# Self products on row halves, means scattered ready multiplied, one row ring for both tail passes, two program ends out

**Trace summary.** The page is one execution under the profiler, slowest core; times in us unless marked ns, Lnnn a source line. Parts: engine busy times, 40 slices in busy tenths (PEclk is TensorE's granted clock), DMA queues, the critical chain, the costliest instruction groups (busy, mean ns, idle before and its releaser), DMA issues. The chain is left out here.

```text
span 2469.4 us, 26539 instructions
## 1 busy us (share of the span) xinstructions
PE 1721.6 (70%) x6804; PEld 892.3 (36%) x6804; DVE 1627.5 (66%) x2533; ACT 877.4 (36%) x1480; POOL 1551.8 (63%) x1463
## 2 busy tenths in 40 slices
PE   2405769999929999189993888934667575662955
PEld 1304653333303333033331334412334265552645
DVE  7945669999857777256665555526777566661865
ACT  3402236666500000188882000003545443330433
POOL 7757777777506777577760477767777477776000
PEclk9557989999959999599997899967888766755988
DMA  5557973333415453133331566616565344321947
GB/s 204 196 97 271 371 275 103 111 107 110 95 53 164 151 154 108 34 83 98 94 96 39 182 191 185 186 57 213 170 203 193 104 157 177 136 75 33 401 176 255
DMA packets 202496, 377.19 MB, mean 153 GB/s; under 512 B 61442, under 2 KB 117642, under 8 KB 202238
## 3 DMA queue, kind: packets, MB, share of 16 engines
q1 hardware_dynamic: 130110, 271.46, 32.4%
q0 software_dynamic: 46704, 52.62, 8.8%
q10 hardware_dynamic: 25552, 51.63, 6.2%
HBM read 242.73 MB, written 138.60 MB: 154 GB/s over the span
## 5 line engine op out<-in xcount | busy, mean ns | idle before, releaser
L1588 POOL DMA_INDIRECT table_dy<-gv_out,sidx x200 | 197.0, 985 | 161.4 <-DVE gv_out L1521 98.7
L1588 POOL DMA_INDIRECT table_x<-gv_out,sidx x200 | 197.0, 985 | 150.8 <-ACT gv_out L1570 95.8
L1588 POOL DMA_INDIRECT table_mean<-en_out,sidx x200 | 229.9, 1150 | 95.5 <-issue 59.2
L1836 POOL DMA_INDIRECT en_changes<-table_dy,gidx x200 | 224.6, 1123 | 75.5 <-issue 61.8
L938 POOL DMA_INDIRECT gs_rows<-table_x,gidx x200 | 206.2, 1031 | 77.2 <-issue 59.6
L911 POOL DMA_INDIRECT edge_channels<-in_x,gidx x200 | 198.6, 993 | 75.0 <-issue 68.7
L911 POOL DMA_INDIRECT edge_channels<-table_x,gidx x200 | 199.4, 997 | 61.0 <-issue 61.0
L1456 PE MATMUL bank<-gv_weighted,wout 128*64 128x512 f32 x400 | 204.3, 635 | 28.8 <-DVE gv_weighted L1497 27.0
L1065 PE MATMUL bank<-edge_channels,wself 128*128 128x512 f32 x400 | 198.8, 620 | 26.0 <-DVE gl_self L1214 21.6
L1073 PE MATMUL bank<-gl_difference,wedge 80*128 80x512 f32 x400 | 198.2, 618 | 0.0
L1758 ACT ACTIVATE en_node_hidden<-bank,AB 128x384 f32<-128x384 f32 x66 | 43.9, 665 | 423.3 <-PE bank L1728 422.1
(11 more groups left out here) (281 smaller groups left out, 4049.1 us busy)
## 6 DMA issues: line engine op xcount, KB each, us to landing
gv_alpha<-alpha_row SPq DMA_DIRECT2D x400, 128.0 KB
h_sum<-in_x SPq DMA_DIRECT2D x13, 960.0 KB, 4.8
table_x<-h_out ACTq DMA_DIRECT2D x13, 960.0 KB, 3.7
gb_sums<-in_x SPq DMA_DIRECT2D x13, 960.0 KB, 5.9
gb_rows<-table_x ACTq DMA_DIRECT2D x13, 960.0 KB
table_xt<-gb_sums SPq DMA_DIRECT2D x13, 960.0 KB
table_x<-gb_next ACTq DMA_DIRECT2D x13, 960.0 KB, 12.5
en_node_sum<-table_xt SPq DMA_DIRECT2D x13, 960.0 KB, 4.9
```

What stands on the lines that cost most here:

```text
L1588: pool.indirect_dma_start(table[:, :], bass.IndirectOffsetOnAxis(ap=m["sidx"][:, t:t + 1], axis=0), OE[k][:, j, :], None, bounds_check=N - ...
L1836: pool.indirect_dma_start(G[p % RING][:, j, :], None, m["DY"][:, :], bass.IndirectOffsetOnAxis(ap=m["gidx"][:, t, 0:1], axis=0)).then_inc( ...
```

**Starting point.**

| what | us |
|---|---|
| median of 3 runs (lowest, highest) | 2469.63 (2461.29, 2469.92) |
| the profiled execution's own time | 2471.1 |
| its span | 2469.4 |
| TensorE busy | 1721.6 (70%) |
| VectorE busy | 1627.5 (66%) |
| GpSimd busy | 1551.8 (63%) |
| ScalarE busy | 877.4 (36%) |
| first logits, to about | 683 |
| second logits, about | 1036 to 1317 |
| tail, first pass, about | 2285 to 2358 |
| tail, second pass, about | 2370 to 2462 |

**Reference program.**

```python
# 50000 nodes of 64 channels; 25000 edges, sorted by dst; 4 heads
h = relu(layernorm(x))
for i in range(2):                                   # two GATv2 blocks, self loops on every node
    h = relu(graph_norm(h))                          # over all nodes, per channel
    xl, xr, ee = h @ Wl[i], h @ Wr[i], ea @ We[i]
    f = leaky_relu(xl[src] + xr[dst] + ee, 0.2)
    alpha = segment_softmax(einsum('ehc,hc->eh', f, att[i]), dst)
    h = segment_sum(xl[src] * alpha, dst).mean(heads) + bias[i]
x = x + (h + residual)
h = relu(layernorm(x))
m = mlp_a(concat([h[src], edge_attr_64]))            # per edge; its last step is @ W2a + b2a
mean = segment_mean(m, dst)                          # 0 for nodes without edges
z = concat([h, mean]) @ W1b + b1b                    # W1b's lower half meets the mean
return x + (relu(batchnorm(z)) @ W2b + b2b)
```

**Change tried.**

- Logits: `wself` holds Wr + Wl on both halves of its rows. The product for the first 128 outputs reads `HD` on partitions 0 to 63, that for the other 128 reads the chunk on 64 to 127. Both now wait for the second hide of ScalarE.
- The two attention blocks become one program, the edge network and the tail another; `meet` (a drain and a semaphore wait) stands where the ends were. GpSimd clears the early semaphores between two of its stages.
- `w2a` is multiplied by W1b's lower half in the setup, so the scattered means are the products already. The first tail pass only transposes them.
- Both tail passes share a ring of five row buffers, filled by one sequence of loads; eight PSUM banks rotate in each, and the outputs have three buffers.

```diff
-            t for ...: w["wself"] is cleared; (w["wself"][C:P, :], a["Wr"][b]) is loaded
+            (w["wself"][0:C, :], a["Wr"][b]), (w["wself"][C:P, :], a["Wr"][b]) are loaded
...
-            step(nc.vector.tensor_tensor(wself[C:P, :], wself[C:P, :], wl2[C:P, b, :], ALU.add))
+            step(nc.vector.tensor_tensor(wself[:, :], wself[:, :], wl2[:, b, :], ALU.add))
...
+        nc.vector.tensor_copy(turned[:, :], bank[0:C, 16:16 + C + 1]).then_inc(lifted, 1)
+        dve.wait_ge(joined, 1)
+        step(nc.vector.tensor_copy(m["w2a"][:, 0:C], bank[0:C + 1, 128:128 + C]))
...
             def project_self(i):
-                pe.wait_ge(hidden, 2 * i + 1)
-                if back:
-                    pe.wait_ge(sourced, i + 1)
-                for f in range(2):
-                    if i >= 2:
-                        pe.wait_ge(apart, 2 * (i - 2) + f + 1)
-                    nc.tensor.matmul(z_bank[i % 2][f][:, :], m["wself"][:, f * P:(f + 1) * P], chunk(i),
+                pe.wait_ge(hidden, 2 * i + 2)
+                if i >= 2:
+                    pe.wait_ge(apart, 2 * (i - 1))
+                for f, of in enumerate((HD[i % 2][:, :], chunk(i, slice(C, P)))):
+                    nc.tensor.matmul(z_bank[i % 2][f][:, :], m["wself"][f * C:(f + 1) * C, f * P:(f + 1) * P], of,
                                      start=True, stop=False, skip_group_check=True).then_inc(zs, 1)
...
                 if i >= 2:
                     act.wait_ge(differed, i - 1)
+                    act.wait_ge(zs, 2 * (i - 1))
                 nc.scalar.activation(HD[i % 2][:, :], of[C:P, :], ACT.Relu, ...
...
                 gat_values(nc, block, held, m, 0, m["T"][1])
-            m.update(weights[1])
-            with ExitStack() as w, programs(nc) as (block, held):
-                gather_sources(nc, block, held, m, w)
+                meet(nc, held, "values0", block.sync, block.tensor, block.scalar, block.vector, block.gpsimd)
+                m.update(weights[1])
+                with ExitStack() as w:
+                    gather_sources(nc, block, held, m, w)
...
-        with ExitStack() as w, programs(nc) as (block, held):
-            edge_network(nc, block, held, a, m, w)
-        with ExitStack() as w, programs(nc) as (block, held):
+        with programs(nc) as (block, held):
+            with ExitStack() as w:
+                edge_network(nc, block, held, a, m, w)
+            meet(nc, held, "means", block.sync, block.tensor, block.scalar, block.vector, block.gpsimd)
+            with ExitStack() as w:
+                node_rows(nc, held, m, w)
...
+    @block.sync                                      # node_hidden: the loads of both passes
+    def _(sp):
+        for n in range(2 * STEPS):
+            s, k = n % STEPS, n % TAIL_RING
+            p, t = (TAIL, 1) if s == NSUP else (P, SUP)
+            if TAIL_RING <= n < TAIL_RING + STEPS:
+                sp.wait_ge(turned, min(NB * (n - TAIL_RING + 1), UNITS))
+            if n >= TAIL_RING + STEPS:
+                sp.wait_ge(used, n - TAIL_RING - STEPS + 1)
+            sp.dma_start(X[k][0:p, 0:t, :], rows_of(m["MEAN"] if n < STEPS else m["XA"], s)).then_inc(loaded[k], 16)
+            if n < STEPS:
...
+                sp.dma_start(ZN[0:p, at], m["ZB"][0:p, at]).then_inc(fetched[s], 16)
...
-                nc.tensor.matmul(banks[4 + u % 4][0:p, 0:w], m["w1m"][0:p, 0:p], MC[u % 4][0:p, 0:w], start=True, stop=True
-                                 ).then_inc(z, 1)
-                nc.scalar.activation(MC[u % 4][0:p, 0:w], banks[u % 4][0:p, 0:w], ACT.Copy).then_inc(means, 1)
-                nc.vector.tensor_tensor(ZN[0:p, u * W:u * W + w], banks[4 + u % 4][0:p, 0:w], ZN[0:p, u * W:u * W + w],
+            nc.vector.tensor_tensor(ZN[0:p, u * W:u * W + w], banks[u % 8][0:p, 0:w], ZN[0:p, u * W:u * W + w],
                                     ALU.add).then_inc(summed, 1)
...
+            bias(0)                                  # node_out, VectorE
+            for s in range(STEPS):
+                if s + 1 < STEPS:
+                    bias(s + 1)
+                if s >= RING:
+                    dve.wait_ge(stored[s % RING], 16 * (s // RING))
...
+                dve.wait_ge(out, units(s)[-1] + 1)
+                dve.sem_inc(used, 1)
```

More of the change, by code:

```diff
@@ L53 @@
 PARTS, LANE = 3, 32
+TAIL_RING = 5
 def grid_view(table):
@@ L134, in build @@
             m.update(weights[0])
-            with ExitStack() as w, programs(nc) as (block, held):
+            with programs(nc) as (block, held):
                 gather_edges(nc, block, held, a, m)
+                early = ExitStack()
+                all_met, = sems(held, nc, "softmax0", "met")
                 with ExitStack() as parts:
[L138 to L142, removed]
+                    setup_scratch(nc, block, early, a, m, parts)
+                    setup_edges(nc, block, early, m, parts)
+                    gat_weights(nc, block, early, m, weights, parts)
+                meet(nc, early, "setup", block.sync, block.tensor, block.scalar, block.vector)
+                norm_coefficients(nc, block, early, m, "gn0", m["AB"], a["gn_weight"][0:1, :], a["gn_bias"][0:1, :],
                                   a["gn_mean_scale"][0:1, :])
-                meet(nc, held, "norm0", block.tensor, block.scalar, block.vector)
-                gat_base(nc, block, held, a, m)
-                meet(nc, held, "base0", block.sync, block.tensor, block.scalar, block.vector)
+                meet(nc, early, "norm0", block.tensor, block.scalar, block.vector)
+                gat_base(nc, block, early, a, m)
+                m["met"] = meet(nc, held, "base0", block.sync, block.tensor, block.scalar, block.vector)
                 gat_logits(nc, block, held, a, m, 0, m["DY"], weights[1]["biasb"])
@@ L163, in build @@
-        with ExitStack() as w, programs(nc) as (block, held):
-            edge_network(nc, block, held, a, m, w)
[L165 to L171, removed]
+                @block.gpsimd
@@ new lines, in _ @@
+                def _(pool):
+                    pool.wait_ge(m["met"], 4)
+                    early.close()
+                meet(nc, all_met, "softmax0", block.sync, block.tensor, block.scalar, block.vector, block.gpsimd)
+                gat_values(nc, block, held, m, 0, m["T"][1])
+                meet(nc, held, "values0", block.sync, block.tensor, block.scalar, block.vector, block.gpsimd)
+                m.update(weights[1])
+                with ExitStack() as w:
+                    gather_sources(nc, block, held, m, w)
+                    norm_coefficients(nc, block, held, m, "gn1", m["AB"], a["gn_weight"][1:2, :], a["gn_bias"][1:2, :],
+                                      a["gn_mean_scale"][1:2, :], shift=a["gat_bias"][0:1, :], marked=True)
+                    meet(nc, held, "norm1", block.sync, block.tensor, block.scalar, block.vector)
+                    gat_logits(nc, block, held, a, m, 1, m["MEAN"], None)
+                    meet(nc, held, "logits1", block.sync, block.tensor, block.scalar, block.vector)
+                    gat_softmax(nc, block, held, m, 1)
+                    meet(nc, held, "softmax1", block.sync, block.tensor, block.scalar, block.vector, block.gpsimd)
+                    gat_values(nc, block, held, m, 1, m["DY"])
@@ new lines, in build @@
+        with programs(nc) as (block, held):
+            with ExitStack() as w:
[3 more added lines that the diff above has]
+                node_rows(nc, held, m, w)
+                node_hidden(nc, block, held, m)
+                meet(nc, held, "nodes", block.tensor, block.scalar, block.vector)
+                norm_coefficients(nc, block, held, m, "bn2", m["AB"], a["g2"], a["be2"], None)
+                meet(nc, held, "norm_nodes", block.tensor, block.scalar, block.vector)
+                node_out(nc, block, held, m, out)
@@ L183, in meet @@
 def meet(nc, held, name, *engines):
-    met, = sems(held, nc, name, "met")
+    met = sems(held, nc, name, "met")[0] if isinstance(held, ExitStack) else held
     for engine in engines:
@@ L192, in _ @@
             eng.wait_ge(met, len(engines))
+    return met
 def sems(held, nc, stage, *names):
@@ L276, in _ @@
         for w in weights:
-            for t in (w["wself"][:, :], w["att"][:, :, :], w["wmean"][:, :], w["linear"][:, :], w["lin0"][:, :]):
+            for t in (w["att"][:, :, :], w["wmean"][:, :], w["linear"][:, :], w["lin0"][:, :]):
                 nc.gpsimd.memset(t, 0.0).then_inc(zeroed, 1)
@@ L296, in setup_loads @@
     for b, w in enumerate(weights):
-        loads += [(w["wself"][C:P, :], a["Wr"][b]), (w["wedge"][0:C, :], a["Wl"][b]), (w["wedge"][C:C + DE, :], a["We"][b]),
+        loads += [(w["wself"][0:C, :], a["Wr"][b]), (w["wself"][C:P, :], a["Wr"][b]), (w["wedge"][0:C, :], a["Wl"][b]), (w["wedge"][C:C + DE, :], a["We"][b]),
                   (w["biasb"][:, :], a["gat_bias"][b, :].partition_broadcast(P))]
@@ L723, in _ @@
                                         start=True, stop=True)
```

(203 more changed lines are left out.)

30 lines of the change are left out of this document (12 added, 18 removed).

**Effect.** Run time went down by 1.0%.

| | before | after |
|---|---|---|
| median, us (lowest to highest, 4 runs each) | 2469.78 (2461.29 to 2471.10) | 2443.70 (2438.78 to 2449.43) |
| ratio, 95% interval | 1 | 0.9897 (0.9876 to 0.9917) |
| span of the profiled execution, us | 2469.4 | 2447.6 |
| TensorE busy, us | 1721.6 | 1633.2 |
| VectorE busy, us | 1627.5 | 1622.5 |

The change saves 26.1 us, a little over 1%. The forecast was 2415 us with 2397 to 2438 as its range; the median lies 5.7 us above the range, and 26.1 us were saved where 55 were forecast.

What follows compares the result with a forecast made beforehand. The prediction gave each stage its own limit (VectorE in the tail passes, TensorE behind the gathers in the second logits) and summed savings of 20 + 2 + 16 + 12 + 5 = 55 us to 2415 us, 8 in 10 between 2397 and 2438.

Steps and rivals of the forecast that it cites:

- Second tail pass, 20 us: Second tail pass: five buffers filled by one sequence let loads run ahead, VectorE sets 70 us with its fill; 20 us less.
- First tail pass, 2 us: First tail pass: stays with VectorE (0.98 us per unit, 66 units); losing a product and a copy shortens its start, 2 us.
- Two program ends, 16 us: Gaps between last scatter and first load at the two removed ends: 8 us less at each, 16 together.
- Self products on row halves, 17 us: Logits of both blocks: halves run side by side, about 0.9 us less per chunk; 12 us in second block, 5 in first.
- TensorE ends at 1317, some five chunks behind, and can only catch up: Second block's logits: last gather starts at 1288; TensorE can catch up to about three chunks behind, worth 12 us.
- In the first block, where 5 us were forecast: First block's logits: gathers end at 658, TensorE at 683, with VectorE 95% busy; 5 us gained.
- the slack that the prediction saw up to the gathers: Second block's logits: last gather starts at 1288, TensorE ends at 1317, some five chunks behind.
- The way to a slower end: Logits: no overlap and a 0.81 us wait in each of 100 chunks; 17 us gain lost, 81 added, 2513 us; slower 0.03.

**Why the prediction was wrong.**

The main cause of the measured saving is the second tail pass. Its residual rows come from a ring of five that is filled during the first pass and runs ahead. From the first bias addition to the last store it fell from 87.6 to 62.3 us, and VectorE's wait for rows from 30.5 us to none. With the loads held back to the lead that they had before, and all else of the change kept, the pass took 84.4 us and the kernel took 2460.9 us.

**Second tail pass, 20 us: right mechanism, sized too small.** The prediction let VectorE set the pass at 70 us. With the 4.4 us ahead of it, the first load of rows (4.7 us before, now landed before the coefficients are ready), the gain is 29.7 us. VectorE is 97% busy in the pass's middle (29.02 of 30 us, 2390 to 2420) and TensorE keeps up at the granted clock of 1.00.

**First tail pass, 2 us: there, and given back.** From its first load to VectorE's last statistics it took 73.3 us before and 70.3 after. But the small transfer of the statistics that follows now shares the DMA engines with the first residual rows (205 GB/s from 2360 to 2370 us, where it was 10). The chain of waits, before and then after (start us, us, what):

```profile
2360.18 2.24 DMA stats<-stats
```

```profile
2361.99 5.86 DMA stats<-stats
```

It takes 3.6 us longer; where at most three row loads may run ahead, it takes 2.25 us. So the coefficients stand 84.5 us after the first load, where it was 83.8.

**Two program ends, 16 us: about 2 in the profiles.** This is one of the two steps that failed. The prediction priced the gaps and not what the ends did in them. The gaps became 5.1 and 2.8 us shorter (15.6 to 10.5, 12.9 to 10.1), not 8 each, as GpSimd's drain after its scatters, 7.25 us in the first gap and 7.56 in the second, stands in a program end and in a meeting alike. And 5.8 us came back at the last two ends, which clear more semaphores (28 clears in place of 9 at the end of the kernel): 2.7 us ahead of the edge network (13.5 to 16.2) and 3.1 us at the end of the kernel (7.2 to 10.3). With both ends put back the kernel took 2441.2 us, not more than the 2443.7 of the change.

**Self products on row halves, 17 us: nothing.** This is the larger failure. That the two halves run side by side was right: they start 10 ns apart, and from their start to the logit products it is 1.06 us in place of 1.88. This agrees with the Trainium skill, TensorEngine Tiling (Array Packing), section Key Properties: "Different tiles can execute LdWeights and Matmul in parallel". What failed was the step "TensorE ends at 1317, some five chunks behind, and can only catch up": it took the engine with 92% busy time, behind the gathers, for the one that set the pace. The pace of the second logits, 5.4 us per chunk before and 5.3 in most turns after, was a ring of waits: VectorE's two sums per chunk (they empty the PSUM banks that the self products fill), self product, logit product, then ScalarE's chain (it rectifies the self products, keeps the logits and hides, that is activates, the next rows), then VectorE's difference and scan, and only behind these, in program order, the next sums. Two chunks share one turn, of 10.82 us before and 10.59 after. A full product could start after the first sum; the pair needs both, which takes back 0.59 of its 0.82 us. The 0.23 us per turn that remain would be 6 us in 25 turns; the stage as a whole is not shorter (297.9 us before, 299.8 after), as TensorE's granted clock fell four times in it. Where it did not fall, in the profile of the change with both program ends put back, the stage took 292.9 us. In the first block, where 5 us were forecast, VectorE was full: busy 94.6 of 100 us before and 95.2 after (400 to 500 us), while TensorE went from 100 to 89.7.

With the self products back on all rows the kernel took 2445.1 us. With VectorE's sums moved ahead of its difference and scan in the second block, and nothing else, it took 2425.2 us: the slack that the prediction saw up to the gathers was there (the stage took 277.3 us in place of 299.8), but another order opened it, not a faster TensorE. Nor were the gathers a fixed floor: their last now starts at 1275.1 us, in the change at 1286.3 and before it at 1288.5. With this order and full products it took 2420.7 us.

**The way to a slower end (no overlap of the halves, and a new wait on ScalarE's second hide in every chunk): did not come.** The halves overlap, and the new wait does not show: TensorE's self products wait for VectorE's sums.

**What is left.** Tail and ends give 32 us in the profiles, and the medians differ by 26. The stretch to the first edge product is 4.3 us longer after, but runs with the same code there spread from 375.0 to 379.5 us. The two logits are 2.8 and 1.9 us longer. At the start of the second, TensorE's granted clock rose later. Rows of the kernel before and then of the kernel after, by stretches of 10 us (stretch, its length, busy us of TensorE, of its weight loads, of VectorE, ScalarE and GpSimd, granted clock, DMA share, GB/s):

```profile
1040.00:1050.00 10.00, 8.11 (x16) 3.60 (x16) 4.78 (x5) 8.07 (x12) 7.56 (x9) 0.69 0.44 100
1050.00:1060.00 10.00, 6.93 (x17) 2.59 (x18) 6.19 (x8) 6.00 (x11) 7.56 (x9) 0.83 0.14 25
```

```profile
1040.00:1050.00 10.00, 4.29 (x10) 1.30 (x10) 4.76 (x5) 6.38 (x10) 7.66 (x8) 0.50 0.47 119
1050.00:1060.00 10.00, 8.80 (x19) 2.67 (x18) 5.61 (x7) 6.39 (x11) 7.59 (x8) 0.50 0.13 26
```

After, TensorE stood at 0.50, its lower level of 1.2 GHz, through both stretches, having been busy for 4.29 us of the first where it was for 8.11 before. Later in that stage it fell again, four times for a few us (it is 0.57, 0.57, 0.60 and 0.58 over the 4 us from 1132, 1187, 1241 and 1306). Rows of the change, and then of the change with both program ends put back, for a stretch ahead of the first fall and for the fall itself:

```profile
1070.00:1132.00 62.00, 49.86 (x188) 16.86 (x185) 38.85 (x48) 53.32 (x83) 47.68 (x48) 1.00 0.36 99
1132.00:1136.00 4.00, 3.65 (x10) 0.55 (x10) 2.17 (x3) 1.77 (x3) 3.09 (x4) 0.57 0.41 117
```

```profile
1070.00:1132.00 62.00, 49.65 (x188) 16.82 (x189) 37.30 (x47) 53.50 (x83) 47.73 (x47) 1.00 0.35 100
1132.00:1136.00 4.00, 2.94 (x15) 0.95 (x13) 2.27 (x3) 3.71 (x7) 3.09 (x4) 1.00 0.25 50
```

Three of the falls make a turn of 12.2 us out of one of 10.59, and the last makes the last chunk some 2 us longer: nearly all of the 6.9 us between the two stages (299.8 and 292.9 us), and what the row halves had saved there. TensorE had been busy for 80% of the time ahead of the fall in both executions, so why the clock fell in one and not in the other stays open. Of the five profiles with row halves three show four such falls and two none; the three with full products show none after 1070 us.

**What to carry to other kernels.**

An engine that is over 90% busy need not set the pace: follow one chunk round its waits, in the program order of every engine, and see which wait would end earlier if the part to be changed took no time. When work is paired to run side by side, count the waits of both partners, since the pair starts with the later one. When a barrier is removed, ask where the work that stood in it (drains, semaphores to clear) goes; and when VectorE waits for loads at every step, a deeper ring that fills during the stage before can win most of those waits.

**What was not expected of the hardware.**

GpSimd's drain after its indirect scatters takes 7.2 to 7.6 us in the traces (7.25 and 7.56 in the two gaps), in a program end and in a plain meeting alike, and is most of the 10 us that are left in each gap. A second tail pass with reads and writes of 960 KB at once held the DMA engines at 416 GB/s (2390 to 2420 us, a busy share of 1.01) with VectorE still at 97% busy, so both limits lie close together there. And the small transfer of the statistics, on the path, went from 2.24 to 5.86 us when prefetched rows ran beside it. Semaphores left for a later end cost time there: 28 clears in place of 9 made the last barrier 3.1 us longer.
